# The same calls of a scan-and-experts kernel in another order on all five engines

## What was changed

Loads: layer 0's input weights are loaded alone, Wd[0] by ScalarE's queue ahead of its tokens, Wi[0] by SyncE's; layer 1's follow on ScalarE's queue under a semaphore of their own. The broadcasts of Wo[1] and Ws[1] go from GpSimd's queue to SyncE's. The broadcast of w1's first rows (`w10`) is loaded behind w3. TensorE gets 21 matmuls of 128 columns whose result isn't read (`fill`, `fill_later`). All else is a new order of the calls that were there, on GpSimd, ScalarE, VectorE and TensorE.

```diff
         @block.sync
             load_x(sp, 0, 0)
-            for k, w in enumerate((Wd, Wi)):
-                sp.dma_start(wdi[:, :, k, :], w.rearrange("l d n -> d l n")).then_inc(wdi_here, 16)
+            sp.dma_start(wdi[:, 0, 1, :], Wi[0]).then_inc(wdi_here, 16)
             load_x(sp, 1, 0)
...
+            for w, v in enumerate((Wo, Ws)):
+                sp.dma_start(wos1[:, w, :], v[1].partition_broadcast(B)).then_inc(wos1_here, 16)
...
-            for i, w in ((0, w1), (2, w3), (1, w2)):
+            for i, w in ((0, w1), (2, w3)):
                 sp.dma_start(wf[:, i, :, :], w.rearrange("e d o -> d e o")).then_inc(w_here[i], 16)
-                if i == 0:
-                    sp.dma_start(w10[:, :, :], w1[:, 0, :].partition_broadcast(P)).then_inc(w10_here, 16)
+            sp.dma_start(w10[:, :, :], w1[:, 0, :].partition_broadcast(P)).then_inc(w10_here, 16)
+            sp.dma_start(wf[:, 1, :, :], w2.rearrange("e d o -> d e o")).then_inc(w_here[1], 16)
...
         @block.gpsimd
-            for w, v in enumerate((Wo, Ws)):
-                pool.dma_start(wos1[:, w, :], v[1].partition_broadcast(B)).then_inc(wos1_here, 16)
...
-                pool.wait_ge(wdi_here, 32)
+                pool.wait_ge(wdi1_here, 32)
...
-            selections(0)
             expert_columns()
             middle_rows()
+            low_rows()
             thresholds()
-            low_rows()
+            selections(0)
             selections(1)
             selections(2)
             spread_inputs()
+            small_columns()
             block_parts()
-            small_columns()
+            rates(0)
             blocks(0, 0)
-            rates(0)
+            rates(1)
             gate_rows()
-            rates(1)
             output_biases()
-            gate_columns()
+            bias_rows()
             blocks(0, 1)
-            bias_rows()
             blocks(1, 0)
             blocks(1, 1)
+            gate_columns()
+            third_biases()
             low_weights(1, 0)
-            third_biases()
+            normalise(0)
             low_weights(1, 1)
-            normalise(0)
             low_weights(1, 2)
             low_weights(1, 3)
+            normalise(1)
+            normalise(2)
             low_weights(2, 0)
...
         @block.scalar
+            act.dma_start(wdi[:, 0, 0, :], Wd[0]).then_inc(wdi_here, 16)
             load_x(act, 0, 1)
...
+            for k, w in enumerate((Wd, Wi)):
+                act.dma_start(wdi[:, 1, k, :], w[1]).then_inc(wdi1_here, 16)
...
             states_high(0)
-            first_weights(0)
+            last_high()
+            high_weights(1)
+            high_weights(2)
             states_high(1)
-            last_high()
-            first_weights(1)
-            high_weights(2)
             keep(0)
             rstd_of(0)
+            first_weights(0)
+            first_weights(1)
             normalise(0)
...
         @block.vector
+            deltas(0, 0)
             lower(0, 1)
-            deltas(0, 0)
+            drives(0, 0)
+            scan(0, 0)
             constants()
-            drives(0, 0)
+            deltas(0, 1)
             ffn_columns()
-            deltas(0, 1)
-            scan(0, 0)
             drives(0, 1)
             scan(0, 1)
-            first_less(0)
             second_constants()
             lower(1, 0)
             lower(1, 1)
-            first_less(1)
...
             states_low(0)
-            first_low_weights(0)
             last_low()
-            states_low(1)
-            first_low_weights(1)
+            first_less(0)
+            first_less(1)
             moments2(0)
             aggregates(0)
+            states_low(1)
...
+            first_low_weights(0)
+            low(0)
             shift(1)
-            low(0)
-            aggregates(2)
+            first_low_weights(1)
...
         @block.tensor
+            def fill(n):
+                pe.wait_ge(warmed, 1)
+                for _ in range(n):
+                    pe.matmul(bank[1][:, 0:P], ones16[:, :], ones16[:, :], start=True, stop=True)
+
+            def fill_later(n):
+                pe.wait_ge(xT_done, 2)
+                for _ in range(n):
+                    pe.matmul(bank[3][:, 0:P], ones16[:, :], ones16[:, :], start=True, stop=True)
...
             centred()
+            fill(8)
+            inputs1(0)
             turn(1, 0)
-            inputs1(0)
             turn(1, 1)
             columns()
+            output_weights()
             scales1(0)
-            output_weights()
             inputs1(1)
             scales1(1)
             composites()
+            proj_tokens(2)
             constants()
+            fill_later(8)
             ffn_columns()
-            proj_tokens(2)
+            fill_later(5)
+            part(ZD2, 0, 0, z2d_mm)
             proj_tokens(1)
             proj_bias(2)
-            proj_bias(1)
-            part(ZD2, 0, 0, z2d_mm)
             last_inputs()
...
             transposes(0)
-            proj_bias(3)
-            proj_class(3)
+            gates(0)
             first_layer(0)
-            gates(0)
             first_layer(1)
...
```

More of the change, by code:

```diff
@@ L194, in program @@
                              "gate_rows_done", "mid_done", "thr_done", "sel_done"))
+        wdi1_here = sem("wdi1_here")
         warmed, b2w3_out, b3_sum = sem("warmed"), sem("b2w3_out"), sem("b3_sum")
@@ L515, in _ @@
             low_weights(2, 3)
-            normalise(1)
-            normalise(2)
-            normalise(3)
             second_low(0)
@@ L522, in _ @@
             second_low(3)
+            normalise(3)
             second_low(4)
@@ L699, in _ @@
             centred()
-            turned(1, 0)
             scale1(0)
             inputs_out(0)
+            turned(1, 0)
+            turned(1, 1)
             columns()
-            turned(1, 1)
+            output_weights()
             scale1(1)
             rate(0)
-            output_weights()
             rate(1)
@@ L713, in _ @@
             composites(0)
+            composites(1)
+            decays(0, 0)
             exponential(0, 1)
+            composites(2)
             logarithm(0, 1)
-            decays(0, 0)
-            composites(1)
+            composites(3)
             decays(0, 1)
-            composites(2)
-            composites(3)
             exponential(1, 0)
@@ L725, in _ @@
             decays(1, 0)
-            high_weights(1)
             decays(1, 1)
@@ L729, in _ @@
             states_high(0)
-            first_weights(0)
+            last_high()
+            high_weights(1)
+            high_weights(2)
             states_high(1)
-            last_high()
-            first_weights(1)
-            high_weights(2)
             keep(0)
             rstd_of(0)
+            first_weights(0)
+            first_weights(1)
             normalise(0)
             keep(1)
+            keep(2)
+            high(0)
             rstd_of(1)
-            high(0)
-            keep(2)
+            rstd_of(2)
             normalise(1)
+            normalise(2)
             first_high(0)
-            rstd_of(2)
             first_high(1)
-            keep(3)
             gate_exps(0)
-            rstd_of(3)
+            high(1)
+            second_whole(0)
             first_high(2)
-            second_whole(0)
             second_whole(1)
             first_high(3)
-            high(1)
             second_whole(2)
             first_high(4)
-            normalise(2)
+            weight_rows(0)
+            keep(3)
             first_high(5)
-            weight_rows(0)
-            normalise(3)
-            second_whole(3)
+            rstd_of(3)
             second_high(0)
@@ L765, in _ @@
             gate_exps(1)
+            second_whole(3)
             second_high(2)
@@ L770, in _ @@
             second_high(4)
+            normalise(3)
             first_high(10)
+            weight_rows(1)
             first_high(11)
+            second_high(5)
+            high(2)
             first_high(12)
-            weight_rows(1)
+            second_high(6)
             first_high(13)
+            high(3)
             first_high(14)
-            high(2)
-            second_high(5)
-            second_high(6)
+            second_high(7)
             first_high(15)
-            high(3)
             first_high(16)
-            second_high(7)
+            gate_exps(2)
             first_high(17)
-            gate_exps(2)
             second_high(8)
+            second_high(9)
             first_high(18)
-            second_high(9)
             second_high(10)
+            second_high(11)
             first_high(19)
             first_high(20)
-            second_high(11)
-            first_high(21)
             weight_rows(2)
             second_high(12)
+            first_high(21)
             second_high(13)
+            second_high(14)
             first_high(22)
+            second_high(15)
             first_high(23)
-            second_high(14)
```

(189 more changed lines are left out.)

## What the kernel has to compute

```python
def scan_layer(x, Wd, bd, Wi, bi, A_log):            # states N = 32
    delta = softplus(x @ Wd + bd); u = x @ Wi + bi
    decay = exp(-delta * softplus(A_log)); drive = delta * u
    return scan(lambda h, t: decay[t] * h + drive[t])          # over the 512 tokens

def attn(x):                                         # two layers, hidden is returned
    for l in range(2):
        hs = scan_layer(hidden, ...)
        hidden = hs @ Wo[l] + bo[l] + (hs[:, -1] @ Ws[l] + bs[l])[:, None, :]

def ffn(x):                                          # E = 8 experts
    cw = the two largest of softmax(x @ gate_w.T + gate_b), 0 for the other experts
    return sum(cw[..., e] * (relu(relu(x @ w1[e] + b1[e]) @ w2[e] + b2[e]) @ w3[e] + b3[e]) for e in range(E))

x = x + attn(layernorm(x))
x = x + ffn(layernorm(x))
```

## Baseline

| what | value |
|---|---|
| time, median of 2 executions | 112.75 us (110.25 and 115.24) |
| the profiled execution, its own time | 108.97 us |
| the profiled execution, its span | 107.3 us |
| TensorE busy | 99.6 us (93%) |
| VectorE busy | 82.4 us (77%) |
| GpSimd busy | 68.6 us (64%) |
| ScalarE busy | 67.8 us (63%) |
| chain that ended last, by engine | TensorE 61%, VectorE 15%, GpSimd 13%, issue 7%, ScalarE 1% |
| the first expert matmul starts at | 31.98 us |
| the last expert matmuls end at | about 104 us |

### Its profile

One profiled execution on the slowest core, in us unless ns is written; L12 is line 12 of the kernel. 1 busy time (PEld: TensorE's weight loads), 2 busy tenths in 40 slices (PEclk: granted clock), 3 DMA queues, 4 the chain that ended last, 5 costly groups with the idle time before them and its releaser, 6 DMA issues.

```text
span 107.3 us, 2518 instructions
## 1 busy us (share of the span) xinstructions
PE 99.6 (93%) x840; PEld 59.4 (55%) x840; DVE 82.4 (77%) x220; ACT 67.8 (63%) x143; POOL 68.6 (64%) x95
## 2 busy tenths in 40 slices
PE   5949999998979999999999999999999999999970
PEld 2424664662433535456655776665676556678860
DVE  2366489899989996999989899998298797845210
ACT  3235695598389999985698427469388666824200
POOL 5988689999799033578008435428808899994440
PEclk9995899999999999999999999999999999999999
DMA  2968549400000000470008910004963997002103
GB/s 47 310 154 237 59 86 265 122 2 3 0 3 0 0 0 6 128 269 0 9 6 290 419 73 6 0 2 123 412 257 79 391 263 254 9 0 65 32 6 98
DMA packets 9529, 12.03 MB, mean 112 GB/s; under 512 B 1147, under 2 KB 8427, under 8 KB 8748
## 3 DMA queue, kind: packets, MB, share of 16 engines
q1 hardware_dynamic: 8715, 11.17, 34.0%
q10 hardware_dynamic: 640, 0.56, 1.6%
q0 software_dynamic: 160, 0.13, 0.5%
HBM read 10.75 MB, written 1.11 MB: 111 GB/s over the span
## 4 chain that ended last, share of the span: by engine, by line
PE 61%; DVE 15%; POOL 13%; issue 7%; ACT 1%; DVEq 0%; POOLq 0%
PE bank L1437 21%; PE bank L1419 5%; PE bank L1418 5%; PE bank L1421 5%; PE bank L1398 5%; PE bank L1399 5%; PE bank L1402 5%; DVE stats L945 2%; POOL sel L361 2%; PE bank L1373 2%; PE bank L1340 2%; POOL wos L335 1%; DVE l L1024 1%; PE bank L1364 1%; PE bank L1446 1%
## 5 line engine op out<-in xcount | busy, mean ns | idle before, releaser
L483 POOL TENSOR_TENSOR l<-ub,h 128x512 f16<-128x512 f32 x32 | 36.6, 1163 | 25.3 <-ACT h L695 22.6
L695 ACT ACTIVATE h<-ub 128x512 f16<-128x512 f32 x32 | 19.6, 626 | 11.4 <-DVE ub L1037 9.4
L1037 DVE SCALAR_TENSOR_TENSOR ub<-bank,nb,cwb 128x512 f32<-128x512 f32 x28 | 20.1, 745 | 5.5 <-PE bank L1421 3.8
L682 ACT ACTIVATE h<-bank 128x512 f16<-128x512 f32 x32 | 18.8, 591 | 7.5 <-PE bank L1402 5.7
L1024 DVE SCALAR_TENSOR_TENSOR l<-bank,h 128x512 f16<-128x512 f32 x32 | 21.5, 684 | 2.1 <-ACT h L682 2.1
L1437 PE MATMUL bank<-wh,h 128*128 128x128 f16 x128 | 12.4, 219 | 0.0
L1437 PE MATMUL bank<-wh,l 128*128 128x128 f16 x128 | 12.4, 219 | 0.0
L1437 PE MATMUL bank<-wl,h 128*128 128x128 f16 x128 | 12.4, 219 | 0.0
L1421 PE MATMUL bank<-l,wh 128*128 128x512 f16 x32 | 12.2, 380 | 0.1
L1402 PE MATMUL bank<-xl,wh 128*128 128x512 f16 x32 | 12.1, 379 | 0.1
L1418 PE MATMUL bank<-h,wh 128*128 128x512 f16 x32 | 12.1, 379 | 0.0
(11 more groups left out here) (178 smaller groups left out, 185.4 us busy)
## 6 DMA issues: line engine op xcount, KB each, us to landing
cwb<-cw_rows SPq DMA_DIRECT2D x6, 1024.0 KB, 5.8
wf<-in_L_ffn_w SPq DMA_DIRECT2D x3, 512.0 KB, 12.1
cwb<-cw_rows SPq DMA_DIRECT2D x2, 512.0 KB, 4.5
result<-xt SPq DMA_DIRECT2D x3, 256.0 KB, 8.2
xt<-n_L_attn_shot_embeddings ACTq DMA_DIRECT2D x2, 256.0 KB, 4.3
xt<-n_L_attn_shot_embeddings SPq DMA_DIRECT2D x2, 256.0 KB, 4.3
cwb<-in_L_ffn_w SPq DMA_DIRECT2D x1, 512.0 KB, 11.0
result<-xt SPq DMA_DIRECT2D x2, 128.0 KB, 1.9
```

Of the source, the lines that this page charges most:

```text
L483: pool.tensor_tensor(l2[:, i % RING, :], ub[:, i % RING, :], h2[:, i % RING, :], ALU.subtract).then_inc(l20_done if i < EARLY else l2_done, 1)
L682: act.activation(h1[:, i % DEPTH, :], Z1[i % 2][:, :], ACT.Relu).then_inc(h1_done, 1)
L695: act.activation(h2[:, i % RING, :], ub[:, i % RING, :], ACT.Copy).then_inc(h20_done if i < EARLY else h2_done, 1)
L1037: v.scalar_tensor_tensor(ub[:, i % RING, :], Z2[i % 2][:, :], nb2[:, e:e + 1], cwb[:, i - EARLY, :], ALU.max, ALU.mult).then_inc(u_done, 1)
```

## Forecast, written ahead of the run

The prediction took the chain through two scans and the second normalisation to the first expert layer as what can shrink; TensorE has no gap from 50 us. 0.9 + 0.3 + 0.4 + 1.0 - 0.6 = 2.0, so 112.75 - 2.0 = 110.75 us, range 107.8 to 113.6.

## Timing with the edit

The edit cost 3.7% of the run time.

The changed kernel took 114.38 us, the median of 11 executions (113.03 to 115.15). The kernel before, run beside it, took 114.59 us, the median of 10 (109.16 to 115.46). The kernel before took 109.16 to 111.02 us in three of its executions and 113.55 to 115.46 us in the other seven, and the ratio, 1.037 (95% interval 1.026 to 1.048), compares only the executions near each kernel's fastest. By the ratio the change is slower, by the two medians, 0.2 us apart, it changes nothing: it is unclear which holds. The profiled execution took 113.74 us with a span of 112.0 us; before it was 108.97 and 107.3 us.

What follows compares the result with a forecast made beforehand.

Steps and rivals of the forecast that it cites:

- The front: Start of the kernel up to the first scans: 0.9 us back from the first input projection, 0.3 us before the scans.
- the first input projection: Layer 0's start on TensorE: late weight tile and slow clock make it 1.93 us against 1.07; some 0.9 us back.
- the order around the first scans: Small constant operations and weight subtractions taken out from in front of the first scans: 0.3 us saved.
- Contention: Layer 2's first half-scan takes 1.16 us while GpSimd builds blocks, layer 1's 0.69; 0.4 us back from layer 2's two.
- Fewer waits in the first expert steps: TensorE's waits in the first expert steps: about 1 us saved, an estimate that no profile row carries.
- w1's preparation: Before the first expert layer: b1 load and following conversion, within 2.9 us, come close to it; 0.6 us charged.
- the later subtraction of w1's first row: Subtraction moved behind the layer-2 scans, bringing b1 load and conversion close to the first expert layer: 0.6 us added.
- the strongest way to a slower kernel: w1's chain becomes the last wait: b1 load issued at about 26 us, first-layer work 2.5 us later, 115.3 us.

## Looking back

### Why the prediction was wrong

The main cause of the measured time is one VectorE operation that the new order puts into an unbroken run of GpSimd. The second drive product of layer 1 (delta times u), with both inputs in SBUF, takes 4.16 us where it took 0.61. With GpSimd's run held back until the scans were done it took 0.68 us, and the kernel fell from 114.38 to 111.59 us. With the run left in its place but a wait before each of its instructions the product took 0.68 us too, and the kernel 112.25 us.

The Trainium skill, "SBUF — State Buffer", section "Who interferes with whom", says that a VectorE instruction with two SBUF inputs contends with a GpSimd instruction that reads SBUF. The trace agrees: layer 2's product, with one input in PSUM, took 0.48 us beside a running block. The same page of the Trainium skill, section "Summary: rules for kernel authors", says that the second one to issue is blocked until the first finishes. Here that would be 0.4 us, an estimate from what is left of one bias operation (14.96 to 15.36 us); the trace shows 3.55 us more than before (4.16 less 0.61), over five instructions.

The forecast of 110.75 us also started from 112.75 us, the middle of two executions 5 us apart (110.25 and 115.24 us). Why the kernel before spreads so stays open.

Point by point:

- **The front: right, and too small.** The prediction gave 0.9 us for the first input projection, which it put down to TensorE's clock, and 0.3 us for the order around the first scans. The projection takes 1.07 us in place of 1.93, at a granted clock of 1.00 (2.4 GHz) in place of 0.50 (1.2 GHz). It also begins 1.92 us earlier (6.22 us), and the first scan 3.20 us earlier (16.41 to 13.21 us). What the loads, the fillers and the order each gave was not separated.
- **Contention: the step that failed.** The prediction read contention only where the trace before showed it, in layer 2's scans, and expected 0.4 us back. Those did get better (1.16 and 1.01 us to 0.68 and 0.75). But an earlier chain meets GpSimd somewhere else, and what GpSimd runs at the new time was not asked. The missing term is 3.55 us. With another 1.14 us, for the small operations that now stand between the first scan and the product and a wait among them (0.37 us), it turned the lead of 3.20 us into a lag of 1.49.
- **The clock: a missing term that follows from it.** TensorE waits 3.56 us for the scan, its clock stands at 0.50 (1.2 GHz) from 20 to 25 us, the bias products grow from 1.93 to 2.56 us, and ScalarE's high part of the states waits behind them. With 56 matmuls in the wait whose result isn't read the clock stayed at 1.00, and from the second half-scan of layer 1 to the normalisation it took 11.04 us in place of 13.53. The time did not fall (114.84 us); the next item gives the likely reason.
- **A gain that moves the next meeting.** In each of the three runs in which the normalisation came earlier with GpSimd's low parts of w2 unmoved, its two VectorE operations took 3.00 us in place of 0.68, held by that run. So removing the first held operation gave back 2.8 us and not all of it. With GpSimd's blocks held and its low parts of w2 moved behind VectorE's part of the normalisation, the two took 0.68 us and the first expert matmul came at 31.23 us (37.06 in the changed kernel), but the time was still 111.10 us.
- **Fewer waits in the first expert steps: too large.** The prediction took 1 us. From the first expert matmul to the last additions it is 72.06 us before and 71.78 after, 0.28 us. With both of GpSimd's runs out of the way it is 75.24 us (31.23 to 106.47), at a clock of 0.68 and 0.63 from 30 to 40 us. Where the clock was 1.00 throughout, that kernel took 109.86 us, still no less than the lowest executions of the kernel before (108.80 to 109.86 us beside the experiments). So the lower clock is not all that is left, and the rest was not found.
- **w1's preparation: the named danger, and not the main cause.** The prediction charged 0.6 us for the later subtraction of w1's first row and named the later load of b1 behind it as the strongest way to a slower kernel, at 115.3 us. That is near the time measured, but 3.00 of the 5.08 us by which the first expert matmul is late are lost before the normalisation begins. The other 2.08 us are lost after it, where w1's low parts come late: one takes 1.11 us, and the first expert matmul waits last, 0.22 us, for the next. With the subtraction left out of the kernel in which both of GpSimd's runs were out of the way, the first expert matmul came only 0.27 us earlier, and at a clock of 1.00 the time was 109.41 to 109.81 us against 109.86. What w1's late place costs in the changed kernel itself was not tested.

### What to carry to other kernels

When a new order brings an engine forward, look up what the engine that it contends with will be running at the new time: a saving priced from the contention of the old trace says nothing on that. Here a wait of one line that kept GpSimd's run away from a critical VectorE operation was worth its cost (114.38 to 111.59 us). Follow the gain to the end of the chain: here it met a second run of GpSimd and then TensorE's lower clock.

### What the runs showed of the hardware

A VectorE operation that finds GpSimd at work can be passed over by several GpSimd instructions in a row: 4.16 us for one of 0.61 us, 3.00 us for two of 0.68 together, each time when it began 0.05 to 0.10 us after a GpSimd instruction began. A gap of 0.08 us, made by a semaphore wait, let it in (0.68 us). Other VectorE operations got in without a gap. One that began 0.19 us into a block of an equally unbroken run got in after that one block, and the next block waited for it (1.49 us in place of 1.03). In the kernel before, the drive product itself began 0.51 us into a GpSimd operation that the next followed at once, and took 0.61 us. What decides between the two was not tried.
